# Low parts of gated heads and of wo on VectorE, output norms first on GpSimd, squares ahead of rounding on ScalarE

## The edit

Nothing is computed otherwise; operations change engine or place. `gated_low` moves from GpSimd to VectorE, each right after its `gate_aggregate` or nearly so. The subtraction that makes `wo_lo` in the loop moves to VectorE as well (that of pair 0 stays on GpSimd). On VectorE, `gate_aggregate(p, 0)` now stands ahead of `value_sums(p + 1, 1)`. On GpSimd, `output_factor` follows `output_norms` at once, the low parts of weights come in one piece, and the loads of the high parts are issued ahead of `query_norms`. On ScalarE, the Silu of the gates goes ahead of `queries_out`, its Tanh becomes a function of its own behind it, and the second head is squared before it is rounded.

```diff
--- before.py
+++ after.py
@@ -547,49 +547,29 @@
                     pool.wait_ge(x_b, 2 * p)
                 pool.tensor_tensor(norm[:, 3], norm[:, 1], norm[:, 2], ALU.mult).then_inc(factor_set, 1)
 
-            def gated_low(p, hh):
-                pool.wait_ge(g_hi_set, 2 * p + hh + 1)
-                if p >= 1:
-                    pool.wait_ge(o_mm, 2 * (p - 1) + hh + 1)
-                pool.tensor_tensor(g_lo[hh][:, :], gated[hh][:, :], g_hi[hh][:, :].bitcast(F32), ALU.subtract).then_inc(g_lo_set, 1)
-
             for p in range(-1, NPAIR + 1):
                 nxt, cur, prv = p + 1 < NPAIR, 0 <= p < NPAIR, p >= 1
                 ahead = cur and p + 2 < NPAIR
-                of_queries = ahead and p % 2 == 0
                 if p < 0:
                     query_norms(0)
                 if prv:
                     output_norms(p - 1)
+                    output_factor(p - 1)
                 if ahead:
                     pool.wait_ge(attn_set, 4 * p + 2)
                     low_queries(p + 2)
-                    if not of_queries:
-                        low_weights(p + 2, 0, 1)
-                if prv:
-                    output_factor(p - 1)
-                if of_queries:
-                    low_weights(p + 2, 0, 1)
-                if ahead:
-                    low_weights(p + 2, 1, 2)
+                    low_weights(p + 2, 0, 3)
                 if nxt:
                     key_norms(p + 1)
-                if nxt and cur:
-                    low_weights(p + 1, 3, 1)
-                if cur:
-                    gated_low(p, 0)
-                if nxt:
                     value_norms(p + 1)
                     scales(p + 1)
-                if p + 2 < NPAIR:
-                    query_norms(p + 2)
+                if ahead:
+                    load_high_out(p + 2)
                 if p + 3 < NPAIR:
                     load_high_queries(p + 3)
                     load_high(p + 3)
-                if ahead:
-                    load_high_out(p + 2)
-                if cur:
-                    gated_low(p, 1)
+                if p + 2 < NPAIR:
+                    query_norms(p + 2)
 
             ln_rstd_of(3)
 
@@ -812,6 +792,8 @@
             def gates_out(p):
                 act.wait_ge(g_mm, p + 1)
                 act.activation(silu[:, :, :].rearrange("p h t -> p (h t)"), bank[ZB], ACT.Silu).then_inc(silu_set, 1)
+
+            def gates_tanh(p):
                 act.wait_ge(silu_set, p + 1)
                 if p >= 2:
                     act.wait_ge(gated_set, 2 * (p - 1))
@@ -863,13 +845,15 @@
                 if cur:
                     gated_high(p, 0)
                     aggregate_squares(p, 0)
+                if nxt:
+                    gates_out(p + 1)
                 if p + 2 < NPAIR and cur:
                     queries_out(p + 2)
                 if nxt:
-                    gates_out(p + 1)
+                    gates_tanh(p + 1)
                 if cur:
+                    aggregate_squares(p, 1)
                     gated_high(p, 1)
-                    aggregate_squares(p, 1)
                 if p < 0:
                     queries_out(1)
             act.preload_act_table(ACT.Sigmoid)
@@ -1175,6 +1159,19 @@
                 if p >= 1:
                     dve.wait_ge(g_lo_set, 2 * (p - 1) + hh + 1)
                 dve.tensor_tensor(gated[hh][:, :], bank[AGG_BANKS[hh]][:, 0:OWN], gate[p % 2][:, hh, :], ALU.mult).then_inc(gated_set, 1)
+
+            def gated_low(p, hh):
+                dve.wait_ge(g_hi_set, 2 * p + hh + 1)
+                if p >= 1:
+                    dve.wait_ge(o_mm, 2 * (p - 1) + hh + 1)
+                dve.tensor_tensor(g_lo[hh][:, :], gated[hh][:, :], g_hi[hh][:, :].bitcast(F32), ALU.subtract).then_inc(g_lo_set, 1)
+
+            def low_out(p):
+
+                dve.wait_ge(wb_in[p % 2], 16 * (p // 2 + 1))
+                dve.wait_ge(wo_hi_in[p % 2], 16 * (p // 2 + 1))
+                dve.tensor_tensor(wo_lo[:, p % 3].rearrange("p h c -> p (h c)"), w_raw[p % 2][:, KD * PW:],
+                                  wo_hi[:, p % 3].rearrange("p h c -> p (h c)").bitcast(F32), ALU.subtract).then_inc(wo_lo_set, 1)
 
             def output_squares(p):
                 dve.wait_ge(ss_mm, p + 1)
@@ -1250,13 +1247,16 @@
                     queries_low(p + 1)
                 elif nxt:
                     queries_low(p + 1)
+                    gate_aggregate(p, 0)
                     value_sums(p + 1, 1)
-                if cur and nxt:
-                    gate_aggregate(p, 0)
+                    low_out(p + 1)
+                if cur:
+                    gated_low(p, 0)
                 if p + 2 < NPAIR:
                     query_sums(p + 2)
                 if cur:
                     gate_aggregate(p, 1)
+                    gated_low(p, 1)
 
             ln_norm(3)
             ln_low(3)
```

## The computation

```python
qg = _split_heads(tokens @ Wqg)            # DK = 64 query columns, 128 gate columns a head
kv = _split_heads(tokens @ Wkv)
queries, keys, values = l2norm(queries), l2norm(keys), l2norm(values)
sim  = einsum('bhid,bhjd->bhij', queries, keys)
attn = square(relu(1.0 - r * (1.0 - sim)))
aggr = einsum('bhij,bhjd->bhid', attn, values)
out  = tanh(|aggr|) * aggr / |aggr| * tanh(silu(gates)) * exp(ls_hws)
return out @ Wo                            # (tokens, 16 * 128) @ (16 * 128, 256)
```

## Baseline

| what | value |
|---|---|
| time before | 280.38 us, median of 2 runs (276.68 and 284.08) |
| profiled execution: its own time, and its span | 276.45 us, 274.7 us |
| spans of the 8 cores | 267.3 to 274.7 us |
| granted TensorE clock, mean of each core | 0.979 to 0.997 |
| PE busy | 249.0 us, 91% |
| DVE busy | 181.8 us, 66% |
| POOL busy | 163.8 us, 60% |
| ACT busy | 160.5 us, 58% |

### Its profile

How to read it: one execution, slowest core, us unless ns; L and a number is a source line. 1 busy time by engine, 2 the same in 40 slices (tenths; PEclk the granted TensorE clock), 3 DMA queues, 4 the chain that set the end, 5 groups by cost and what they waited for, 6 DMA issues and landing times. The chain is left out here.

```text
span 274.7 us, 4947 instructions; the slowest of 8 cores (267.3 to 274.7 us)
## 1 busy us (share of the span) xinstructions
PE 249.0 (91%) x1677; PEld 212.9 (78%) x1677; DVE 181.8 (66%) x439; ACT 160.5 (58%) x330; POOL 163.8 (60%) x221
## 2 busy tenths in 40 slices
PE   7899899999989989999795999979999789997995
PEld 6688676776777878878694799778998779986794
DVE  7687997876767766468355569397582785825543
ACT  8626578887443553588456474684656837663242
POOL 8562942005023095974996889788999788572400
PEclk9999999999999999999999899999999999999998
DMA  5939590000302954005071380341713401000001
GB/s 142 280 117 173 97 182 4 1 0 2 104 32 84 274 140 155 2 0 137 7 216 44 109 231 7 134 138 40 263 44 134 136 0 41 0 0 4 0 1 38
DMA packets 10280, 24.12 MB, mean 88 GB/s; under 512 B 1488, under 2 KB 4432, under 8 KB 10256
## 3 DMA queue, kind: packets, MB, share of 16 engines
q1 hardware_dynamic: 7376, 15.42, 20.4%
q0 software_dynamic: 2880, 8.39, 11.2%
HBM read 21.19 MB, written 0.26 MB: 78 GB/s over the span
## 5 line engine op out<-in xcount | busy, mean ns | idle before, releaser
L783 ACT ACTIVATE relu<-psum,bias,scale 128x256 f32<-128x256 f32 x64 | 31.8, 568 | 13.7 <-PE psum L1705 13.4
L1125 DVE TENSOR_TENSOR attn<-relu 128x512 f32<-128x512 f32 x32 | 29.0, 910 | 14.4 <-ACT relu L783 14.3
L470 POOL TENSOR_TENSOR w_lo<-w_raw,w_hi 128x512 fp32r<-128x512 f32 (+1 forms) x24 | 27.6, 1173 | 13.8 <-DMA w_hi<-in_wb 13.8
L1717 PE MATMUL psum<-attn,vsb 128*128 128x256 f32 x128 | 31.7, 392 | 0.0
L985 DVE CUSTOM_DVE_ANT_0 xn<-psum,maskrow 128x512 f32<-128x512 f32 (+1 forms) x64 | 27.3, 487 | 5.3 <-PE psum L1377 4.8
L692 ACT ACTIVATE U<-psum 128x512 f32<-128x512 f32 (+1 forms) x48 | 21.7, 529 | 9.7 <-PE psum L1401 9.7
L1717 PEld LDWEIGHTS psum<-attn,vsb 128*128 128x128 f32 x128 | 23.9, 196 | 2.9
L831 ACT ACTIVATE g_hi<-gated 128x256 fp32r<-128x256 f32 x16 | 6.7, 417 | 32.4 <-DVE gated L1177 32.4
L1742 PE MATMUL psum<-wo_hi,g_hi 128*128 128x256 f32 x32 | 10.2, 319 | 10.7 <-DVE res L1193 7.2
L554 POOL TENSOR_TENSOR g_lo<-gated,g_hi 128x256 fp32r<-128x256 f32 x16 | 12.8, 798 | 10.9 <-ACT g_hi L831 10.8
L1704 PE MATMUL psum<-q_hi,kst 128*128 128x256 f32 x64 | 17.6, 303 | 0.0
(11 more groups left out here) (235 smaller groups left out, 771.3 us busy)
## 6 DMA issues: line engine op xcount, KB each, us to landing
w_raw<-in_wb SPq DMA_DIRECT2D x8, 896.0 KB, 5.2
w_hi<-in_wb POOLq DMA_DIRECT2D x8, 640.0 KB, 6.1
ffn_raw<-in_w SPq DMA_DIRECT2D x3, 768.0 KB, 8.5
wo_hi<-in_wb POOLq DMA_DIRECT2D x8, 256.0 KB, 6.2
kpair<-U SPq DMA_DIRECT2D x9, 128.0 KB, 3.6
qs<-U SPq DMA_DIRECT2D x9, 128.0 KB, 3.6
qw_raw<-in_wq SPq DMA_DIRECT2D x4, 256.0 KB, 5.1
qw_hi<-in_wq POOLq DMA_DIRECT2D x4, 256.0 KB, 4.3
```

Source lines behind the costliest of these rows:

```text
L470: pool.tensor_tensor(w_lo[p % 2][:, at], w_raw[p % 2][:, at], w_hi[p % 2][:, at].bitcast(F32), ALU.subtract).then_inc(w_lo_set, 1)
L783: act.activation(relu[hh][:, j, :], bank[SIM_BANKS[j // 2]][:, (j % 2) * OWN:(j % 2 + 1) * OWN], ACT.Relu, bias=bias[p % 2][:, j, hh:hh + ...
L1125: dve.tensor_tensor(attn[hh][:, 2 * i:2 * i + 2, :], r, r, ALU.mult).then_inc(attn_set, 1)
L1717: last = pe.matmul(bank[AGG_BANKS[hh]][:, 0:OWN], vsb[p % 2][:, j, hh, :], attn[hh][:, j, :], start=(j == 0), stop=(j == TB - 1))
```

## Timing with the edit

Run time went down by 3.8%.

The changed kernel takes 266.9 us (median of 11 runs) against 276.5 us for the kernel before (median of 10, the first two among them): a ratio of 0.962, 95% interval 0.958 to 0.966, about 10.5 us faster. The forecast was 274.5 us with a range of 270 to 280.

A forecast was written before the change was run, and what follows sets the result against it. TensorE was taken to bound the loop, with about 13 us idle to win. 276.6 - 3.4 (factor waits) - 1.2 (Silu waits) + 1.4 (VectorE's work) gave about 273.5; expected new VectorE waits made it 274.5 us, range 270 to 280.

The forecast's parts named there:

- The sign: Whole kernel: faster, 276.6 to 274.5 us; chances 0.22 faster by over 2%, 0.66 within 2%, 0.12 slower.
- It is not what TensorE waits for most of the time, so this buys little: On GpSimd: losing two g_lo and one wo_lo, 2.9 us a pass, only brings scales and loads 1 to 2 us earlier.
- The rest stays: TensorE's 7.2 us of waits for the output bank freed in add_head: all beyond 3.4 us was to remain.
- The output factor behind the output norms: On GpSimd: output_factor right behind output_norms removes VectorE's two waits for the factor in add_head, 3.4 us.
- The earlier Silu: On ScalarE: saves TensorE's three short waits ahead of project_out, 1.2 us.
- The charge of 1.4 us for VectorE's extra work: VectorE gains 1.8 us a pass, roughly 1.3 ahead of the second gate_aggregate; charged 7 x 0.2 = 1.4 us.
- The rival: VectorE becomes the bound, 1.3 us more ahead of the second head each pass, ending near 282 us; chance of slower 0.12.

## Looking back

### Why the prediction was wrong

The sign was right and the size was not: 276.5 to 266.9 us, a ratio of 0.962 (0.958 to 0.966), where 274.5 us with a range down to 270 was forecast. The main cause of the gain is that GpSimd lost the g_lo subtractions, 1.6 us a pass, and so came to the output norms sooner. With g_lo alone on VectorE the kernel took 270.2 us, a ratio of 0.983 to the kernel before, measured beside it at 274.7 us, and the loop over the pairs of heads lost 4.9 of its 8.7 us. With g_lo on VectorE and spare subtractions of the same size put back on GpSimd it took 276.7 us (1.002, beside 275.3 us).

**"It is not what TensorE waits for most of the time, so this buys little"**, said of the 2.9 us a pass taken from GpSimd, is the step that failed. The profile of before names GpSimd in few of TensorE's waits, but two engines stood between them. In passes 1 to 5 of the loop's 0 to 7 GpSimd began the output norms about 3 to 4 us after their sums of squares (nsq) were ready. ScalarE's list is in order, and its Tanh of the norm stands ahead of the second head's relu: that Tanh started 4.8 to 5.3 us behind the sums, against 3.9 us (4.1 in pass 1) once g_lo had left GpSimd. Relu, VectorE's square and add_head followed late, and TensorE waited for the output bank that add_head frees (the bank wait). The waits of ScalarE for the norms, 7.8 us on one core (2.7 of them in the last pass, where they stayed), were there to be read in the profile of before and were not priced.

**"The rest stays"**, said of the bank waits beyond the 3.4 us in which VectorE waited for the factor, failed for the same reason. The forecast saw rightly that VectorE's square ended only just before the factor came, took the square's time as given, and did not ask what had made it late. On the mean of the cores the bank wait was 4.9 us before and 0.5 us after; on the slowest core 7.2 and 0.3.

**The output factor behind the output norms**, priced at the full 3.4 us: this was VectorE's wait for it on the slowest core; on the mean of the cores it was 1.4 us. The move alone, on the kernel before, took those waits away on every core and brought a ratio of 0.996 (0.993 to 0.999), or 1.3 us of the loop. The factor came 2.2 us sooner in pass 1, and VectorE was not there to use it. With the load gone, GpSimd's new order as a whole, the factor and the loads together, was worth 1.6 us of the loop.

**The earlier Silu, priced at 1.2 us**: TensorE's waits for Silu, 1.2 us on the mean of the cores, were gone in every run with g_lo on VectorE, ScalarE's old order kept. ScalarE's new order was worth 1.6 us of the loop with all else changed (putting the old order back gave 267.8 us, ratio 0.975, interval 0.970 to 0.981), by another of its moves: the second head's square, ahead of its rounding, ended 0.42 us behind its gate in place of 0.72. On the kernel before the new order was worth nothing (276.5 us, 1.004, interval 1.000 to 1.009), as the squares of the queries, now behind Silu, kept VectorE from that gate.

**The charge of 1.4 us for VectorE's extra work**, ahead of the second head's gate, was not paid. In every run with g_lo on VectorE that gate began 0.04 us behind the end of the aggregation that it needs, in every pass of every core but one pass of one core. TensorE's wait for the second head's square did grow from 2.7 to 5.0 us, but only in place of its waits for Silu and for the first g_lo in the same stretch: the three were 5.2 us in all before and 5.0 with g_lo moved. The rival, VectorE as the new bound near 282 us, did not come. g_lo and wo_lo took 0.42 and 0.69 us there, 1.5 us a pass, and much of it fell into time in which VectorE had stood idle: its wait for the next sums of squares went from 1.87 us a pass to 0.38 on one core.

**The wait in the first pass**, TensorE's wait ahead of the first output product, was left out of the sum. It was 1.2 us on the mean of the cores (1.9 us on the slowest), named in the profile as one for wo_lo; it vanished in the run that moved g_lo and left wo_lo on GpSimd, so it was g_lo's. Moving wo_lo as well was worth no more than 0.6 us of the loop.

The means of the loop over eight cores, from one profiled execution of each kernel, add up like this, in the order in which the runs allow: 130.5 us before, 4.9 off for g_lo on VectorE, 0.6 for wo_lo, 1.6 for GpSimd's order, 1.6 for ScalarE's, 121.8 us after. The first step also holds VectorE's earlier gate of the first head, which no run tried by itself; with spare work on GpSimd it brought nothing, and what it adds once GpSimd is relieved is not shown. The parts do not stand by themselves: the two orders alone gave 0.4% and nothing.

The metric fell by nearly 2 us more than the mean of the loop, as it takes the slowest core: the loops of the eight cores ranged from 128.1 to 134.4 us before and from 120.2 to 124.7 after. The difference goes with TensorE's clock. In the profile of before, up to the end of pass 6, TensorE was granted half of its clock for a while on three cores alone (spans of 273.5 to 274.7 us, the others at most 271.2), each time within 1.3 us of the end of a bank wait of 2.2 to 3.0 us, and those passes took 19.4 to 20.4 us. The forecast priced a wait at its own length. In the changed kernel one core had such a stretch up to that point, behind a wait of 1.9 us for the low part of the query weights (`qw_lo`), and it was the slowest.

On the price of a subtraction, the Trainium skill (GPSIMD Engine Reference, Elementwise — side-by-side cycle accounting) puts a two-input f32 add on GpSimd at 1.96 times VectorE's time, measured at 2,048 elements. The means of this case's traces come close for subtractions of 256 and 512 elements: 0.81 against 0.42 us, and 1.32 against 0.69, both 1.9 times. The first mean holds stretched ones: on core 0 of the kernel before, 13 of the 16 subtractions of 256 elements took 0.71 to 0.77 us, 1.7 to 1.8 times VectorE's, and three took 1.24 us.

### What to carry to other kernels

When an engine that is 60% busy hands small results to an in-order engine, look at how long after its input is ready it begins them, and at what stands behind the consumer in its list; a wait two engines away will carry the name of the last one. Test a suspected load by putting spare work of the same size back: if the time returns, it was the engine's time and not the result. When one wait grows and another shrinks in the same stretch of an engine's list, add them up before the first is called a cost. An order that looks better on one engine may show nothing until another engine's list is changed, so a bundle of moves is not priced by its parts alone.

### What the runs showed of the hardware

Operations of GpSimd and VectorE that ran at the same time stretched each other. On core 0 of the kernel before, from 156.8 to 159.1 us:

```profile
156.82 0.75 POOL L554 TENSOR_TENSOR g_lo<-gated,g_hi 128x256 fp32r<-128x256 f32 x1
156.91 1.23 DVE L1125 TENSOR_TENSOR attn<-relu 128x512 f32<-128x512 f32 x1 [0.22 <-ACT relu L783]
...
157.52 1.51 POOL L536 TENSOR_TENSOR ninv<-nsq,expo 128x4 f32<-128x4 f32 x1
```

On this core a square that met no GpSimd subtraction took 0.68 to 0.69 us. The power of four elements a partition took 1.48 to 1.53 us in the five passes where a square was running when it began, and 1.00 us in passes 1 to 6 of the changed kernel, where none was. The factor of four elements took 0.61 to 0.72 us where it began during a square, and 0.20 us apart from one. So an operation taken off GpSimd can also shorten those around it: the mean square went from 0.92 to 0.78 us between the slowest cores. The Trainium skill (GPSIMD Engine Reference, Specifications) says that GpSimd shares its interfaces to SBUF with VectorE, with contention when VectorE has two inputs in SBUF; the square reads two, and the trace agrees.

TensorE's clock fell for a while behind some of its long waits. Pass 1 on core 6 of the kernel before, then the same products on core 0:

```profile
149.10 0.36 PE L1742 MATMUL psum<-wo_hi,g_hi 128*128 128x256 f32 x1 [3.02 <-DVE res L1193]
...
149.88 3.37 PE L1717 MATMUL psum<-attn,vsb 128*128 128x256 f32 x8
```

```profile
145.94 0.36 PE L1742 MATMUL psum<-wo_hi,g_hi 128*128 128x256 f32 x1 [1.85 <-DVE res L1193]
...
146.73 1.89 PE L1717 MATMUL psum<-attn,vsb 128*128 128x256 f32 x8
```

From 150.1 to 153.5 us the granted clock of core 6 was 0.50, the lower of the two levels (1.2 of 2.4 GHz), and 1.00 before and after; core 0 stayed at 1.00 through the pass. The pass took 20.4 us on core 6 and 17.8 us on core 0. Eight products took 3.37 us at the lower level and 1.89 at the upper.
